# ScalarE's copy of the turned attention output, placed ahead of silu instead of behind it, in a fused attention, state-space and expert kernel

## What was changed

ScalarE's `project`, which is the copy into `attT` with its two waits, moves up in the slot's body. In slot 9 it now stands behind the load of silu's table and ahead of silu itself. The load leaves `soften` and stands in the body. TensorE, VectorE and GpSimd have the same lists as before.

```diff
             def soften(k, q, n):
                 if n == 9:
-                    tables("silu_and_others")
                     act.wait_ge(Bk["z1"].drained, Bk["z1"].empty(k))
                     act.activation(xz[:, q, :, :], xz[:, q, :, :], ACT.Silu).then_inc(silu_ready.sem, 1)
                     tables("natural_log_exp_and_others")
...
                     if has(k):
                         values_out(k, s)
+                    if has(c + 1) and n == 9:
+                        tables("silu_and_others")
+                    if has(c + 2):
+                        project(c + 2, n)
                     if has(c + 1):
                         soften(c + 1, 1 - odd, n)
...
                     if has(k):
                         attend(k, s)
                         heads(k, s)
-                    if has(c + 2):
-                        project(c + 2, n)
                     if has(c + 1):
                         prepare(c + 1, 1 - odd, n)
```

## The program it belongs to

```python
h = window_attention(x)                      # 8x8 windows, 8 heads, 2D rotary, then @ proj_w.T + proj_b
xn = rmsnorm(layernorm(h))                   # the state-space layer, with a residual
xb, z = split(xn @ in_proj_w.T)
xb = silu(causal_conv(xb)); delta = softplus(xb @ projDelta_w.T + b)
s_t = exp(delta_t * A) * s_{t-1} + (xb_t * delta_t) * B_t      # scan over the 4096 tokens of an image
h = h + layernorm(h) + ((s_t . C_t + xb * D) * silu(z)) @ out_proj_w.T
h = h + two_of_six_experts(layernorm(h))     # router, softmax, top 2, three-layer experts
```

## Baseline

| what | value |
|---|---|
| median time | 1611.53 us (1611.37 to 1614.32, 3 runs) |
| the profiled execution: its own time / its span | 1613.73 us / 1611.9 us |
| busy: PE, DVE, ACT, POOL | 75%, 77%, 64%, 69% |
| granted TensorE clock, mean | 0.851 |
| DMA queue share | 67.0% |
| VectorE idle before `hid`, put down to the projection L529 | 33.4 us, 15 times |
| PE idle before L529, put down to the copy into `sq` | 71.5 us, 30 times (two records a product: weight load and matmul) |

### Its profile

The page is one execution under the profiler, slowest core; times in us unless marked ns, Lnnn a source line. Parts: engine busy times, 40 slices in busy tenths (PEclk is TensorE's granted clock), DMA queues, the critical chain, the costliest instruction groups (busy, mean ns, idle before and its releaser), DMA issues.

```text
span 1611.9 us, 25696 instructions
## 1 busy us (share of the span) xinstructions
PE 1214.2 (75%) x7972; PEld 558.6 (35%) x7972; DVE 1240.2 (77%) x1341; ACT 1033.2 (64%) x1973; POOL 1107.6 (69%) x1540
## 2 busy tenths in 40 slices
PE   3764868787978787887879787877878796767565
PEld 1541525252524334252525243342525252212121
DVE  1112798898979798888979897988889897879841
ACT  2245767777685858676775858686767767483521
POOL 2014597878777786878777777878787877776630
PEclk9977968898888889798988989998989888687755
DMA  2002788786868677777878686887878686879810
GB/s 72 3 12 68 209 255 221 198 227 194 235 180 243 188 230 203 208 217 209 214 186 233 183 241 185 231 207 213 220 206 219 189 233 200 233 207 251 219 36 7
DMA packets 205984, 301.64 MB, mean 187 GB/s; under 512 B 70220, under 2 KB 70424, under 8 KB 205720
## 3 DMA queue, kind: packets, MB, share of 16 engines
q1 hardware_dynamic: 205848, 299.99, 67.0%
HBM read 274.75 MB, written 20.97 MB: 183 GB/s over the span
## 4 chain that ended last, share of the span: by engine, by line
PE 35%; ACT 16%; DVE 13%; issue 10%; POOL 10%; DVEq 0%; POOLq 0%; ACTq 0%
DVE hs L1056 7%; POOL hc L1278 6%; PE bank L450 5%; PE bank L717 3%; ACT bank L792 3%; PE bank L616 2%; DVE xd L1046 2%; ACT L782 2%; ACT e L980 2%; PE bank L706 2%; PE both L560 2%; ACT k_heads L992 2%; PE bank L630 2%; PE bank L440 2%; PE bank L685 2%
## 5 line engine op out<-in xcount | busy, mean ns | idle before, releaser
L1278 POOL TENSOR_TENSOR hc<-hs,c_rep 128x512 f32<-128x512 f32 x512 | 651.8, 1277 | 227.3 <-DVE hs L1056 227.2
L1056 DVE TENSOR_TENSOR_SCAN hs<-bank,state,xd 128x512 f32<-128x512 f32 x512 | 646.0, 1274 | 46.4 <-issue 33.6
L792 ACT ACTIVATE bank<-dl,a_neg 128x512 f32<-128x512 f32 x512 | 350.4, 687 | 226.3 <-DVE hs L1056 225.0
L1046 DVE TENSOR_TENSOR xd<-xd,bank 128x1024 f32<-128x1024 f32 x256 | 306.3, 1196 | 12.6 <-PE bank L435 8.1
L450 PE MATMUL bank<-hc,wts 128*32 128x512 f32 x1024 | 166.8, 711 | 3.2 <-POOL hc L1278 2.0
L560 PEld LDWEIGHTS both<-q_diag,k_heads 128*128 128x128 f32 x1024 | 151.1, 212 | 10.8 <-issue 5.0
L560 PE MATMUL both<-q_diag,k_heads 128*128 128x128 f32 x1024 | 148.9, 293 | 0.0
L548 PE MATMUL both<-k_heads,q_diag 64*64 64x512 f32 x512 | 83.1, 722 | 65.8 <-DVE neg_max L1077 37.7
L1077 DVE TENSOR_REDUCE neg_max<-both 128x16 f32<-128x1024 f32 x64 | 77.2, 1206 | 69.5 <-PE both L548 69.5
L717 PE MATMUL bank<-e,wts 64*64 64x512 f32 x384 | 66.6, 768 | 67.6 <-ACT e L980 67.3
L685 PE MATMUL bank<-wT,w_sel 128*128 128x512 f32 x96 | 63.1, 657 | 55.3 <-DVE ew L1145 43.2
(11 more groups left out here) (170 smaller groups left out, 2132.2 us busy)
## 6 DMA issues: line engine op xcount, KB each, us to landing
xd<-xdel_rows SPq DMA_DIRECT2D x512, 256.0 KB, 4.5
dl<-delta_rows SPq DMA_DIRECT2D x512, 256.0 KB, 4.2
delta_rows<-delta SPq DMA_DIRECT2D x16, 512.0 KB, 3.0
xdel_rows<-xdel SPq DMA_DIRECT2D x16, 512.0 KB, 3.2
xin<-in_x_dram SPq DMA_DIRECT2D x32, 128.0 KB, 3.5
q_diag<-rot SPq DMA_DIRECT2D x64, 64.0 KB, 2.9
out_dram<-res SPq DMA_DIRECT2D x256, 16.0 KB
wts<-in_packed_dram SPq DMA_DIRECT2D x1, 1528.5 KB, 6.7
```

The lines of the kernel that those rows point to most:

```text
L792: act.activation(decay_ps[n % 2][:, :], dl[:, n % 4, :], ACT.Exp, scale=a_neg[:, g:g + 1])\
L1046: dve.tensor_tensor(pair, pair, b_ps[:, :].unsqueeze(1).to_broadcast([128, 2, BAND]), ALU.mult)\
L1056: dve.tensor_tensor_scan(hs[:, n % 4, :], decay_ps[n % 2][:, :], xd[:, n % 8, :], state[:, g:g + 1], ALU.mult, ALU.add).then_inc(scanned.s ...
L1278: pool.tensor_tensor(hc[:, n % 8, :], hs[:, n % 4, :], c_rep[:, BAND * h:BAND * h + BAND], ALU.mult)\
```

## Forecast, written ahead of the run

In slot 9 one chain, through ScalarE's late copy, was taken to hold every engine of the scan's ring. 15 rounds x 1.45 = 22 us, 1611.5 - 22 = 1589.5, predicted as 1590 us, range 1580 to 1603.

## Measured

Change in run time: -0.41%.

| kernel | median | against the kernel before |
|---|---|---|
| before | 1613.95 us (1610.56 to 1619.46, 12 runs) | |
| after | 1607.88 us (1601.34 to 1613.29, 12 runs) | ratio 0.9959 (95% interval 0.9941 to 0.9977) |

The change gains 0.41%, about 6.6 us by the ratio (the two medians lie 6.1 us apart). The forecast was 1590 us with 1580 to 1603 as the range. The profiled execution of the kernel after took 1601.34 us and spans 1599.5 us.

What follows compares the result with a forecast made beforehand.

Steps and rivals of the forecast that it cites:

- The copy moves ahead, the projection starts 1.7 us earlier, scan 12 gains 1.6 us: Slot 9: the copy starts about 623.1 instead of 626.30, TensorE's projection ends 627.3 instead of 629.0, the scan gains 1.6 us.
- Silu and all that follows it on ScalarE come 1.1 us later: ScalarE, slot 9: silu runs 1.1 us later, to 625.6; load and small activations end near 627.4, decays near 628.7.
- GpSimd gains 1.1 us in spite of the later router activations, so 1.45 us a round remain: GpSimd gains about 1.1 us, as the router's small activations and its refinement come later; 1.45 us a round taken, 15 rounds.
- A shorter wait may also let TensorE run its projection at a higher clock and gain more: TensorE's projection in slot 9: after a shorter wait it may run at a higher clock and gain more; no size given.
- The way to a slower kernel, a late turning that leaves ScalarE idle ahead of silu: Slot 9: silu, both products and decays come 1.1 us later; over 15 rounds 16 us, 1628 us; chance of slower 0.04.

## Review

### Why the prediction was wrong

In this part d0 and d1 are TensorE's two products of slots 11 and 12 that read what silu wrote, scan n is the scan of slot n, and "low stretch" is a stretch in which the granted TensorE clock was 0.50 (1.2 GHz) instead of 1.00. Starts of scans are counted from scan 11 of the same round, over the eleven rounds of chunks 2 to 12.

**The main cause.** The change removes a wait of 1.7 us on TensorE and makes another of 2.6 us a little behind it, and the low stretch moves along. Before the change TensorE idled for the copy, and in 9 of 11 rounds a low stretch (3.4 us in eight of them, 10.2 us in one) fell on the projection and d0. After the change both run at 2.4 GHz, TensorE then idles 2.57 us for the router's normalized input, and in 8 of 11 rounds a low stretch of 3.4 us falls on d1 and the product that spreads B. It costs 1.7 us where it falls: scan 16 starts at 15.18 us with it and at 13.50 us without. With that gap filled by matmuls of zeros and no product brought forward, the changed kernel took 1584.0 us, 0.9836 of the kernel before, where the plain change stands at 0.9959 (1607.9 us).

**The copy moves ahead, the projection starts 1.7 us earlier, scan 12 gains 1.6 us.** Right. Scan 12 starts at 4.12 us instead of 5.26 to 5.75 us. But of the 1.63 us in the round shown only 0.7 us is order: in rounds without the low stretch the kernel before had scan 12 at 4.83 us. The other 0.9 us is the projection at 2.4 instead of 1.2 GHz (1.16 instead of 2.08 us).

**Silu and all that follows it on ScalarE come 1.1 us later.** Nearly right in size: silu and the second load start 1.0 us later in the round, the decays 0.5 us.

**GpSimd gains 1.1 us in spite of the later router activations, so 1.45 us a round remain.** This step failed, and not at GpSimd itself, whose multiplication behind scan 12 comes 1.46 us earlier in the round shown. What failed is that such a gain remains. Scan 14 still comes 1.63 us earlier, scan 15 1.29 us, but scan 16 only 0.36 us, or 0.26 us at one clock, and the mean round shrinks by 0.66 us (88.45 to 87.79). Ahead of scan 16 VectorE reads the router's product, and in every round with a low stretch near slot 12 it now waits 1.00 to 1.02 us for TensorE there.

Two things were left out of the sum. First, the turning of the router's input stands on TensorE between d0 and d1. It had hidden behind a late d0. In the round shown d0 comes 2.7 us earlier and GpSimd's last step of the router's normalization 0.8 us later, so that step ends last instead. At one clock the turning starts 5.84 instead of 5.17 us behind scan 11, and d1, which stands behind it, gains only 0.19 us. Once that gap was filled, placing the router's three small activations ahead of the first table load as well took the changed kernel from 1583.97 to 1570.38 us, with no low stretch near slot 12 in either. With it d1 starts 0.78 us earlier and scan 16 0.72 us earlier. The decays come forward by that edit too (scan 12 by 0.45 us), so it does not price the router's chain alone. Second, the new wait on TensorE brings its own low stretch.

**"A shorter wait may also let TensorE run its projection at a higher clock and gain more."** Right for the projection and wrong for the round: what the clock gave there it took back about 3.6 us later. In the kernel before, filling the old wait with matmuls of zeros alone gained 17.3 us (ratio 0.9892), more than the change (ratio 0.9959). The forecast put all of the 1.6 us at scan 12 down to the order, while 0.9 us of it was clock.

**The way to a slower kernel, a late turning that leaves ScalarE idle ahead of silu.** It did not come: the copy waited 0.48 us behind the first load in the round shown, and the projection starts 1.25 us behind scan 11 in all eleven rounds.

The Trainium skill, TensorE: Matmul & The Clock Gate, section "HAM oscillation — how this bites in real kernels", tells of a kernel whose waits for transfers bring TensorE's clock down to the lower level again and again. The traces here agree in that filling a wait removed the low stretch behind it, in the changed kernel and in the one before.

What stays open: with the router's small activations ahead of the first load, TensorE still idles 1.76 us ahead of the turning of the router's input, and yet no round has a low stretch near slot 12. Why is not shown. Nor is it shown what sets the differences in the first and last rounds.

### What to carry to other kernels

When a wait is taken from TensorE, follow its program order to the next product that will wait, and count what that product's producers lose by the same edit. Here the chain of three small activations, moved back by 1 us, ended last in the new order; moving them ahead was worth 13.6 us, more than the change won. A matmul that runs slow behind a wait is no proof that taking the wait away wins its slowness back: look at rounds at either clock and compare like with like, since the low stretch may settle behind the next wait. A filled wait (zeros into an accumulator) is a cheap experiment that separates the clock from the order.

### What the runs showed of the hardware

- A low stretch of 3.4 us near slot 12 costs 1.7 us up to scan 16 in the changed kernel (15.18 instead of 13.50 us behind scan 11). In the kernel before it costs 0.4 to 0.9 us at scan 12 and 1.3 to 1.8 us at scan 16.
- Nine matmuls of zeros, 2.11 us of bf16 work, took the low stretch near slot 12 away in all eleven rounds of the changed kernel, and its ratio to the kernel before went from 0.9959 to 0.9836. The mean granted clock rose from 0.852 to 0.871 in the profiled executions.
- A load of ScalarE's table took 1.28 us here, in every kernel. The Trainium skill, ScalarE: Activation LUTs, section "What ACT_TABLE_LOAD costs", has about 1283 ns for the load and about 1380 ns of drain beside it. For the load the trace agrees. The drain isn't seen here: the load of 618.92 starts 0.02 us behind the decay ahead of it (618.20 to 618.90), and the second, 623.10 to 624.38, has work on both sides within 0.02 us.
- A plain copy ran under silu's table with no load of its own and in the same time, 0.60 us. Other copies of its shape in these traces took 0.57 to 0.60 us under the table of exp and ln.
